# A jumped-over path on four engines, rewritten to take one chunk at a time

## The edit

The path behind `If(wide == 1)` is written anew on SP, DVE and PE. Its loops over slabs, with two halves of four chunks unrolled in the body, become loops over single chunks. PE's part has 21 matmuls in the text where it had 105; SP's inner loop has four transfers where it had two; DVE's has one chunk where it had two halves. Three pairs of semaphores become three. Nothing ahead of the branch differs but one semaphore increment of PE at the start.

```diff
--- before.py
+++ after.py
@@ -97,11 +97,12 @@
         wide = sb("wide", [1, 1], I32)
 
 
-        wide_raw = ring_words[:, 0:2, :]
+
+        wide_raw = ring_words[:, 0, 0:COLS]
         wide_x = wide_raw.bitcast(F32)
-        wide_w = ring_words[:, 2:4, 0:HALF * (E + 1)].bitcast(F32).rearrange("p h (s e) -> p h s e", e=E + 1)
-        wide_fixed = ring_words[:, 4, 0:2 * (E + 1)].bitcast(F32).rearrange("p (s e) -> p s e", e=E + 1)
-        wide_tail_raw = ring_words[0:DIR_TAIL, 5, 0:COLS]
+        wide_w = ring_words[:, 1, 0:E + 1].bitcast(F32).rearrange("p (s e) -> p s e", e=E + 1)
+        wide_fixed = ring_words[:, 2, 0:2 * (E + 1)].bitcast(F32).rearrange("p (s e) -> p s e", e=E + 1)
+        wide_tail_raw = ring_words[0:DIR_TAIL, 3, 0:COLS]
         wide_tail = wide_tail_raw.bitcast(F32)
 
         dirs, gens = regions("dirs"), regions("gens")
@@ -125,9 +126,7 @@
         out_done = [sem(f"out_done_{q}") for q in range(NQ)]
         excess, verdict_mm, verdict = sem("excess"), sem("verdict_mm"), sem("verdict")
 
-        wide_landed = [sem(f"wide_landed_{h}") for h in range(2)]
-        wide_conv = [sem(f"wide_converted_{h}") for h in range(2)]
-        wide_used = [sem(f"wide_used_{h}") for h in range(2)]
+        wide_landed, wide_conv, wide_used = sem("wide_landed"), sem("wide_converted"), sem("wide_used")
         wide_tail_landed, wide_tail_conv = sem("wide_tail_landed"), sem("wide_tail_converted")
         wide_fixed_step, wide_step = sem("wide_fixed_step"), sem("wide_weight_step")
         wide_mm_done, wide_post, wide_merged = sem("wide_mm_done"), sem("wide_post"), sem("wide_merged")
@@ -158,16 +157,17 @@
             is_wide = sp.value_load(wide[0:1, 0:1], min_val=0, max_val=1)
             for q in range(NQ):
                 sp.wait_ge(out_done[q], 16)
+            halves = x_stream.rearrange("n h p c -> (n h) p c")
             with sp.If(is_wide == 1):
                 with sp.Fori(0, NQ) as q:
                     sp.wait_ge(wide_merged, past(3 * q))
                     sp.dma_start(wide_tail_raw, x_dirtail[:, bass.ds(q * COLS, COLS)]).then_inc(wide_tail_landed, 16)
-                    with sp.Fori(0, SLABS) as s:
-                        slab = sp.snap(q * SLABS + s)
-                        for h in range(2):
-                            sp.wait_ge(wide_used[h], past(slab))
-                            sp.dma_start(wide_raw[:, h, :], x_stream[bass.ds(slab, 1), h].rearrange("s p n -> (s p) n")
-                                         ).then_inc(wide_landed[h], 16)
+                    with sp.Fori(0, 2 * SLABS) as i:
+                        half = sp.snap(q * 2 * SLABS + i)
+                        for j in range(HALF):
+                            sp.wait_ge(wide_used, half * HALF + j + 1)
+                            sp.dma_start(wide_raw, halves[bass.ds(half, 1), :, j * COLS:(j + 1) * COLS].rearrange("s p n -> (s p) n")
+                                         ).then_inc(wide_landed, 16)
                     sp.wait_ge(wide_merged, past(3 * q + 3))
                     sp.dma_start(rows(q), out_sb[:, 0, :, :]).then_inc(wide_stored, 16)
                     sp.wait_ge(wide_stored, 16 * q + 16)
@@ -354,11 +354,10 @@
                 with dve.Fori(0, NQ) as q:
                     dve.wait_ge(wide_tail_landed, 16 * q + 16)
                     nc.vector.tensor_copy(wide_tail, wide_tail_raw).then_inc(wide_tail_conv, 1)
-                    with dve.Fori(0, SLABS) as s:
-                        for h in range(2):
-                            dve.wait_ge(wide_landed[h], (q * SLABS + s) * 16 + 16)
-                            whole(wide_w[:, h], bass.ds(s * SLAB + h * HALF + W_STREAM, HALF), wide_step, (q * SLABS + s) * 4 + 2 * h)
-                            nc.vector.tensor_copy(wide_x[:, h, :], wide_raw[:, h, :]).then_inc(wide_conv[h], 1)
+                    with dve.Fori(0, CHUNKS) as c:
+                        dve.wait_ge(wide_landed, (q * CHUNKS + c) * 16 + 16)
+                        whole(wide_w, bass.ds(c + W_STREAM, 1), wide_step, (q * CHUNKS + c) * 2)
+                        nc.vector.tensor_copy(wide_x, wide_raw).then_inc(wide_conv, 1)
                     dve.wait_ge(wide_free, past(q))
                     for order, region in enumerate((dirs, gens, acts[0])):
                         so_far = out_sb[:, 0, :, :] if order else rate_terms[:, bass.ds(q * TILES, TILES), :]
@@ -373,8 +372,7 @@
 
         @block.tensor
         def _(pe):
-            for h in range(2):
-                pe.sem_inc(wide_used[h], 1)
+            pe.sem_inc(wide_used, 1)
 
 
             def tile_mm(region, t, entries, slot, start, stop=False, rows=P):
@@ -460,45 +458,30 @@
 
             pe.wait_ge(verdict, 1)
             with pe.If(pe.value_load(wide[0:1, 0:1], min_val=0, max_val=1) == 1):
-                def wide_chunk(region, h, j, weights, start=False):
+                def wide_chunk(region, weights, start=False, stage=wide_x, rows=P):
                     for t in range(TILES):
-                        last = nc.tensor.matmul(region[:, t, 0:E + 1], wide_x[:, h, j * COLS + t * P:j * COLS + (t + 1) * P], weights,
+                        last = nc.tensor.matmul(region[:, t, 0:E + 1], stage[:, t * P:(t + 1) * P], weights[0:rows],
                                                 start=start and t % 2 == 0, stop=False, skip_group_check=True)
                     return last
 
-                def wide_wait(q, s, h):
-                    pe.wait_ge(wide_conv[h], q * SLABS + s + 1)
-                    pe.wait_ge(wide_step, (q * SLABS + s) * 4 + 2 * h + 2)
-
-                def wide_slab(q, s, region):
-                    for h in range(2):
-                        wide_wait(q, s, h)
-                        for j in range(HALF):
-                            last = wide_chunk(region, h, j, wide_w[:, h, j, :])
-                        last.then_inc(wide_used[h], 1)
+                def wide_wait(q, c):
+                    pe.wait_ge(wide_conv, q * CHUNKS + c + 1)
+                    pe.wait_ge(wide_step, (q * CHUNKS + c) * 2 + 2)
 
                 pe.wait_ge(wide_fixed_step, 4)
                 with pe.Fori(0, NQ) as q:
                     pe.wait_ge(wide_merged, past(3 * q))
                     pe.wait_ge(wide_tail_conv, q + 1)
-                    for t in range(TILES):
-                        nc.tensor.matmul(dirs[:, t, 0:E + 1], wide_tail[:, t * P:(t + 1) * P], wide_fixed[0:DIR_TAIL, 0, :],
-                                         start=t % 2 == 0, stop=False, skip_group_check=True)
-                    with pe.Fori(0, 2) as s:
-                        wide_slab(q, s, dirs)
-                    wide_wait(q, 2, 0)
-                    wide_chunk(dirs, 0, 0, wide_w[:, 0, 0, :])
-                    wide_chunk(gens, 0, 1, wide_fixed[:, 1, :], True)
-                    wide_chunk(acts[0], 0, 1, wide_w[:, 0, 1, :], True)
-                    for j in range(2, HALF):
-                        last = wide_chunk(acts[0], 0, j, wide_w[:, 0, j, :])
-                    last.then_inc(wide_used[0], 1)
-                    wide_wait(q, 2, 1)
-                    for j in range(HALF):
-                        last = wide_chunk(acts[0], 1, j, wide_w[:, 1, j, :])
-                    last.then_inc(wide_used[1], 1)
-                    with pe.Fori(3, SLABS) as s:
-                        wide_slab(q, s, acts[0])
+                    wide_chunk(dirs, wide_fixed[:, 0, :], True, wide_tail, DIR_TAIL)
+                    with pe.Fori(0, SHARED) as c:
+                        wide_wait(q, c)
+                        wide_chunk(dirs, wide_w[:, 0, :]).then_inc(wide_used, 1)
+                    wide_wait(q, SHARED)
+                    wide_chunk(gens, wide_fixed[:, 1, :], True)
+                    wide_chunk(acts[0], wide_w[:, 0, :], True).then_inc(wide_used, 1)
+                    with pe.Fori(SHARED + 1, CHUNKS) as c:
+                        wide_wait(q, c)
+                        wide_chunk(acts[0], wide_w[:, 0, :]).then_inc(wide_used, 1)
                     nc.tensor.matmul(gens[0:1, 1, E + 1:E + 2], ones_f[:, :], ones_f[:, :], start=True, stop=True).then_inc(wide_mm_done, 1)
```

## What the kernel has to compute

```python
def _multihot_emb(idx_int, W):
    x = idx_int.astype(jnp.float32)
    emb = jnp.einsum('bv,ev->be', x, W)
    return emb / jnp.sum(x, axis=1, keepdims=True)
rate_emb = emb_rate[rate_idx]
genre_emb = _multihot_emb(genre_idx, W_genre)
director_emb = _multihot_emb(director_idx, W_director)
actors_emb = _multihot_emb(actors_idx, W_actor)
feats = jnp.concatenate((rate_emb, genre_emb, director_emb, actors_emb), axis=1)
return jnp.einsum('bf,ef->be', feats, W_lin) + b_lin
```

## Baseline

| what | value |
|---|---|
| time, median of 3 runs | 220.51 us (220.44 to 220.81) |
| the profiled execution: time / span | 220.57 us / 218.8 us |
| PE matmuls / PE weight loads | 1436 / 1436 |
| DVE busy | 139.3 us (64%) |
| instruction packets, first queue | 12, 0.20 MB in all |
| DVE writes `wide` | at 213.3 us, for 0.15 us |
| PE, load of `wide` to a register | from 213.5 us, 0.74 us |

### One profiled run, no edit

The page is one execution under the profiler, slowest core; times in us unless marked ns, Lnnn a source line. Parts: engine busy times, 40 slices in busy tenths (PEclk is TensorE's granted clock), DMA queues, the critical chain, the costliest instruction groups (busy, mean ns, idle before and its releaser), DMA issues.

```text
span 218.8 us, 3314 instructions
## 1 busy us (share of the span) xinstructions
PE 143.0 (65%) x1436; PEld 126.3 (58%) x1436; DVE 139.3 (64%) x130; ACT 18.8 (9%) x32; POOL 44.4 (20%) x88
## 2 busy tenths in 40 slices
PE   0859799999666665566666666556665655665560
PEld 0759799999455554455455555445554545554450
DVE  6328999999988458844448458834446447855580
ACT  2328700100000000000000000000000000000090
POOL 7930000331342111122211111112221000000000
PEclk9999999589999999999999999999999999999997
DMA  6999999999999999999999999999999999999910
GB/s 202 376 237 214 214 213 213 213 214 216 213 212 213 225 213 212 214 214 214 212 213 214 222 213 213 214 214 215 212 213 213 216 219 213 212 215 214 206 30 27
DMA packets 12875, 45.74 MB, mean 209 GB/s; under 512 B 1452, under 2 KB 2220, under 8 KB 12726
## 3 DMA queue, kind: packets, MB, share of 16 engines
q0 software_dynamic: 11840, 41.99, 95.9%
q1 hardware_dynamic: 1020, 3.53, 4.4%
HBM read 86.97 MB, written 0.52 MB: 400 GB/s over the span
## 4 chain that ended last, share of the span: by engine, by line
DMA 67%; DVE 21%; issue 3%; ACT 2%; PE 2%; POOL 0%; SPq 0%; DVEq 0%; ACTq 0%; POOLq 0%
DMA ring<-x_stream 62%; DVE seen L318 13%; DMA w<-w_pairs 5%; DVE w_rest L266 2%; DVE w_parts L257 2%; ACT junk L226 2%; PE acts L402 2%; DVE onehot L279 1%; DVE sums L294 1%; PE gens L402 1%; DVE rate_i L281 1%; DVE seen L288 1%; ACT junk L237 1%; DVE rate_i L277 1%; DVE onehot L274 1%
## 5 line engine op out<-in xcount | busy, mean ns | idle before, releaser
L318 DVE TENSOR_TENSOR seen<-seen,ring 128x2048 uint32<-128x2048 uint32 x39 | 89.4, 2292 | 60.4 <-DMA ring<-x_stream 59.3
L381 PE MATMUL acts<-w_parts,ring 128*128 128x193 bf16 x1008 | 95.8, 251 | 44.6 <-DMA ring<-x_stream 44.6
L381 PEld LDWEIGHTS acts<-w_parts,ring 128*128 128x128 bf16 x1008 | 83.8, 99 | 55.9 <-DMA ring<-x_stream 55.5
L180 POOL DMA_DIRECT2D ring<-x_stream x78 | 41.5, 553 | 116.3 <-DVE seen L318 112.4
L381 PE MATMUL dirs<-w_parts,ring 128*128 128x193 bf16 x272 | 25.5, 247 | 13.8 <-DMA ring<-x_stream 13.8
L381 PEld LDWEIGHTS dirs<-w_parts,ring 128*128 128x128 bf16 x272 | 21.9, 97 | 17.4 <-DMA ring<-x_stream 17.2
L226 ACT ACTIVATE junk<-ring,minus_one 128x512 bf16<-128x512 uint16 (+1 forms) x3 | 3.4, 1148 | 166.5 <-DMA ring<-x_stream 166.4
L402 PE MATMUL acts<-small_sb,w 128*128 128x128 f32 x50 | 9.7, 375 | 3.5 <-DMA w<-w_pairs 3.5
L402 PEld LDWEIGHTS acts<-small_sb,w 128*128 128x128 f32 x50 | 9.1, 280 | 4.0 <-DMA w<-w_pairs 3.8
L266 DVE TENSOR_TENSOR w_rest<-acts,w_parts 128x512 f32<-128x512 f32 (+1 forms) x7 | 4.4, 635 | 8.2 <-ACT w_parts L214 7.9
L257 DVE TENSOR_TENSOR w_parts<-w_rest,w_parts 128x512 bf16<-128x512 f32 (+1 forms) x11 | 7.0, 646 | 0.0
(11 more groups left out here) (49 smaller groups left out, 48.4 us busy)
## 6 DMA issues: line engine op xcount, KB each, us to landing
ring<-x_stream POOLq DMA_DIRECT2D x79, 512.0 KB, 44.2
w<-w_pairs SPq DMA_DIRECT2D x1, 2048.0 KB, 11.7
w<-w_pairs SPq DMA_DIRECT2D x1, 576.0 KB, 4.0
out<-out_sb SPq DMA_DIRECT2D x4, 128.0 KB, 6.9
small_sb<-small SPq DMA_DIRECT2D x1, 259.0 KB, 4.2
ring<-x_stream POOLq DMA_DIRECT2D x1, 256.0 KB, 45.8
ring<-x_stream POOLq DMA_DIRECT2D x2, 128.0 KB, 46.0
rate_i<-rate SPq DMA_DIRECT2D x1, 48.0 KB
```

The lines of the kernel that those rows point to most:

```text
L180: nc.gpsimd.dma_start(ring[:, n % RING, h * HALF * COLS:(h + 1) * HALF * COLS], x_stream[n, h]).then_inc(landed[n % RING][h], 16)
L318: nc.vector.tensor_tensor(seen[:, :], seen[:, :], ring[:, n % RING, :].bitcast(U32), ALU.bitwise_or).then_inc(checked, 1)
L381: return nc.tensor.matmul(region[:, t, 0:MOVING], entries, w_parts[0:rows, slot, 0:MOVING], start=start and t % 2 == 0, stop=stop, skip_gr ...
```

## Timing with the edit

Faster: a run takes 1.5% less time than it did.

| | before | after |
|---|---|---|
| time, median of 4 runs | 220.47 us (220.39 to 220.81) | 217.17 us (217.00 to 217.34) |
| profiled execution: time / span | 220.57 / 218.8 us | 217.34 / 215.7 us |

The ratio is 0.9847, 95% interval 0.9835 to 0.9859: 3.3 us less, 1.5%.

What follows compares the result with a forecast made beforehand. The matrix stream sets the pace until about 208 us, then PE's branch alone sets the end. Cutting it from 3.80 to about 0.07 us saves 3.5 to 3.7: 220.51 less 3.6 gives 216.9 us, range 216.5 to 217.7.

Steps and rivals of the forecast that it cites:

- The stream of the matrices and the engines that work on it do not change: Until about 208 us: the stream, its matmuls and the OR are the same instructions, so the change does nothing there.
- PE's branch alone sets the end: Last 4 us: PE's branch took 3.80 us from 214.6 us; SP, ready at 215.0 us, waited 3.7 us for PE.
- The branch is long because it waits for a code fetch: PE's branch after the verdict: the long jump goes beyond code already there and waits for a packet of about 16 KB.
- One packet holds about 240 instructions: PE's code: twelve packets go with 2872 executed PE instructions, so one holds about 240, an estimate.
- The short jump lands in code fetched ahead: PE's branch over the rewritten path: its target should lie in code fetched ahead, cutting 3.80 to about 0.07 us.
- The lengths: PE's skipped path: 105 matmuls are about 420 instructions, nearly two packets; 21 are about 84, perhaps 130 with waits and counting.
- The rival: PE's branch: 3.8 us is what any taken branch costs there, so time stays 220.5 us; same time given 0.08.
- The other: PE's branch: the new target still falls just past the fetched code, so time stays 220.5 us; same time given 0.08.
- The branch would fall to 0.07 us: PE's branch after the verdict: it falls from 3.80 to about 0.07 us, bringing PE's drain to about 214.8 us.
- The sum of 3.6 us: End of the kernel: 3.7 us less at most, 3.5 to 3.7 in all; 3.6 was taken off 220.51 us.
- SP's wait of 3.7 us: Final drain: SP was ready at 215.0 us and stood 3.7 us for PE, which drained at 218.5 us.

## Looking back

### Why the prediction was right

The main cause: PE's code comes in blocks (one packet of 16 KB for each 256 instructions, by the count above), and PE's taken branch over the path of 105 matmuls that no normal run enters waited 3.80 us for the block that held its target, while every other engine was at the final drain by 215.0 us, 3.5 us ahead of PE. The rewritten path of 21 matmuls is so short that the target lies in code that PE already has: the branch took 0.23 us, and no packet of code came after 215 us, where before one came at 215.8 us. The time went from 220.47 to 217.17 us.

- The stream of the matrices and the engines that work on it do not change: right. PE has 1436 matmuls in both, DVE is busy for 139.3 us in both.
- PE's branch alone sets the end: right. With only PE's part rewritten the kernel took 217.02 us against 220.12 us.
- The branch is long because it waits for a code fetch: right. With PE's path cut to 89 matmuls (380 instructions) it took 3.91 us, with 81 (348) it took 0.37 us, a step and not a slope; and with the full path of 105 (444) left in place but 140 instructions put ahead of it, 0.48 us and 217.43 us against 220.49 us. With 180 ahead it was 3.45 us again, and the time 220.32 us. A packet of code starts during each of the three branches of 3.45 to 3.91 us and during none of the five of 0.23 to 0.48 us. The edge lies between 348 and 380 instructions from the unshifted branch.
- One packet holds about 240 instructions: near. The trace of before has 256 for each from 51.6 to 204.2 us, and the branches put a block at 244 to 259.
- The short jump lands in code fetched ahead: right. In the kernel after the packet before the branch starts at 204.4 us, 10.6 us before the branch at 215.0 us, and none follows it; the branch took 0.23 us. How many blocks are fetched ahead, no run counts; that it is the block of the branch and the next fits all eight branches.
- The lengths, about 420 instructions and more for the old path and some 130 for the new one: near the count, 444 and 105. The length alone does not decide, though: 444 instructions cost 3.80 us from one place and 0.48 us from another, and the prediction had no term for the place of the branch in its block. For the new path it needs none, since 105 instructions are less than a block and the target is in this block or the next.
- The rival, that any taken branch on PE costs 3.8 us, has fallen by the same runs. The other, that the new target still falls just past the fetched code, did not come true: a path of 348 instructions was already short enough, and the new one has 105.
- The branch would fall to 0.07 us, DVE's figure: mis-sized. It took 0.23 us, and 0.37 to 0.48 us in the four experiments that lost the wait, so the term was 3.56 us and not 3.73. In the time this does not show: with a branch of 0.37 us the kernel took 217.02 us, since SP comes to the drain as late as PE (both at 215.2 us).
- The sum of 3.6 us: measured 3.3 us from the medians, 3.1 to 3.6 us by the interval (220.47 us times 0.0141 to 0.0165), and 3.4 us in the two profiled executions from the verdict to the end. The sum let SP's wait of 3.7 us before its drain go whole or but for 0.2 us; 0.2 us of it stayed, now ended by DVE's drain. The rest is not larger than the spread of the runs (217.00 to 217.34 us).
- The change could have been far smaller in this kernel: taking 24 matmuls out of the path that no normal run enters gave 217.44 us, in one run.

### What to carry to other kernels

Code that is never run can set the end of a kernel: look at the duration of the branch over it, engine by engine, in the rows of the sequencer. Here neither the busy shares nor the chain of work that ended last showed it, which stopped at the verdict; only SP's wait of 3.7 us for PE at the final drain did. PE's branch of 3.80 us stood beside branches of 0.05 us on SP and 0.07 us on DVE, and it was a wait for code. What helped was a rolled loop in the skipped path, or a target within the blocks already fetched. As the edge depends on where the branch stands, an unrelated edit of 40 instructions ahead of it can switch 3 us on or off (217.43 us with 140 added, 220.32 us with 180); leave a margin, and do not credit that step to the edit.

### What the runs showed of the hardware that was not expected

The branch's wait is much longer than the transfer of the code: with 89 matmuls the packet started 1.6 us after the branch did, and the branch ended 2.4 us after that, 3.9 us for 16 KB with the DMA engines otherwise idle. The packet itself took 0.9 us (1.0% of 16 engines' 5.9 us). In the kernel before it was 1.2 us and 2.6 us, and 1.2 us for the packet (3.8% of 16 engines' 2 us). What fills the time after the packet was not tested. Short branches differ too: 0.07 us on DVE, 0.23 us on PE in the kernel after, 0.37 us in three experiments and 0.48 us in one. The one of 0.23 us is the only one on PE that no packet of code follows. Each of the other seven kernels has one that starts 0.7 to 0.8 us after the end of the branch, at 215.9 to 216.0 us where the branch was short and at 219.0 to 219.2 us where it was long, after the end of the span in all seven; that it brings the block behind the target is likely, and not shown. 140 semaphore increments of 51 ns each, 7.1 us on PE's sequencer, cost nothing that shows at the end (branch at 214.7 us, as with none at 214.6 us), since PE had that much time waiting for the stream (58.1 us of its matmuls' waits in that run).
